# An attention and feed-forward kernel: all parts written without loops, six mask tiles of 64 on VectorE, and a quarter of the value product moved between two transposes

**Profiler page.** The page is one execution under the profiler, slowest core; times in us unless marked ns, Lnnn a source line. Parts: engine busy times, 40 slices in busy tenths (PEclk is TensorE's granted clock), DMA queues, the critical chain, the costliest instruction groups (busy, mean ns, idle before and its releaser), DMA issues.

```text
span 2021.9 us, 35826 instructions
## 1 busy us (share of the span) xinstructions
PE 1848.3 (91%) x11736; PEld 1382.2 (68%) x11736; DVE 1025.4 (51%) x2378; ACT 794.4 (39%) x1720; POOL 913.0 (45%) x729
## 2 busy tenths in 40 slices
PE   6999994798999999999788999999999989999998
PEld 5888882455555555555476877777777777877787
DVE  5555553788878778778653322424124241242411
ACT  3222222688878778788431211213112121121200
POOL 0112115899999999999312222131221312213121
PEclk9999996899999999999888999999999999999999
DMA  8787877535325334431322464454535545355453
GB/s 275 259 308 263 299 258 252 184 127 188 107 87 191 122 108 149 146 127 43 133 90 78 145 205 129 157 183 152 175 126 162 182 155 168 125 166 182 130 194 119
DMA packets 196374, 336.13 MB, mean 166 GB/s; under 512 B 10353, under 2 KB 51953, under 8 KB 196209
## 3 DMA queue, kind: packets, MB, share of 16 engines
q1 hardware_dynamic: 191856, 317.11, 47.3%
q0 software_dynamic: 4352, 16.78, 2.3%
HBM read 266.74 MB, written 67.11 MB: 165 GB/s over the span
## 4 chain that ended last, share of the span: by engine, by line
PE 40%; DVE 5%; ACT 4%; issue 2%; DVEq 0%; POOL 0%; ACTq 0%
PE n_ps_h L1384 15%; PE n_ps_y L1403 13%; PE n_ps_m L1320 9%; PE n_ps_y L1320 2%; PE n_ps_m L1314 1%; DVE n_w L1092 1%; ACT n_g_f L1274 1%; DVE n_sel L1101 1%; DVE n_hl L1115 1%; ACT L1274 1%; ACT L1258 1%; ACT L1255 1%; DVE n_w L1096 0%; DVE n_w L1089 0%; ACT n_u L1255 0%
## 5 line engine op out<-in xcount | busy, mean ns | idle before, releaser
L622 POOL TENSOR_TENSOR a_t_s<-a_pos,a_bias_t 128x512 f32<-128x512 f32 x488 | 604.2, 1276 | 18.9 <-PE a_ps_t L665 18.4
L1001 POOL TENSOR_TENSOR n_g_l<-n_g_f,n_g_h 128x512 fp32r<-128x512 f32 x128 | 184.3, 1440 | 694.0 <-DVE n_g_h L1174 694.0
L799 ACT ACTIVATE a_t_s<-a_t_s,a_nmax 128x512 f32<-128x512 f32 x512 | 364.3, 716 | 42.6 <-DVE a_nmax L744 42.6
L744 DVE CUSTOM_DVE_ANT_0 a_t_s<-a_ps_s,a_t_s 128x512 f32<-128x512 f32 x488 | 309.2, 688 | 126.2 <-PE a_ps_s L654 90.0
L1384 PE MATMUL n_ps_h<-n_zT_h,n_w 128*128 128x512 f32 x1024 | 348.1, 402 | 12.4 <-issue 10.3
L665 PEld LDWEIGHTS a_ps_t<-ident,a_t_s 128*128 128x128 f32 x2048 | 229.4, 146 | 152.6 <-issue 102.3
L1174 DVE CAST n_g_h<-n_g_f 128x512 fp32r<-128x512 f32 x128 | 54.6, 426 | 533.7 <-ACT n_g_f L1274 533.7
L1403 PE MATMUL n_ps_y<-n_w,n_g_h 128*128 128x512 f32 x1024 | 316.0, 390 | 0.0
L665 PE MATMUL a_ps_t<-ident,a_t_s 128*128 128x128 f32 x2048 | 290.6, 287 | 23.8 <-ACT a_pT L786 23.8
L1274 ACT ACTIVATE n_g_f<-n_ps_h 128x512 f32<-128x512 f32 x128 | 75.8, 598 | 565.7 <-PE n_ps_h L1384 565.6
L1384 PEld LDWEIGHTS n_ps_h<-n_zT_h,n_w 128*128 128x128 f32 x1024 | 199.4, 195 | 55.7 <-issue 11.0
(11 more groups left out here) (160 smaller groups left out, 2451.8 us busy)
## 6 DMA issues: line engine op xcount, KB each, us to landing
n_w<-wf_d SPq DMA_DIRECT2D x256, 512.0 KB, 4.2
a_pos<-pos_d SPq DMA_DIRECT2D x32, 1024.0 KB, 5.8
a_bias_t<-in_bias POOLq DMA_DIRECT2D x16, 1024.0 KB, 7.5
p_c_raw<-in_ctxT SPq DMA_DIRECT2D x8, 1024.0 KB, 7.2
p_x_raw<-in_x SPq DMA_DIRECT2D x8, 1024.0 KB, 9.3
p_m_raw<-in_mask SPq DMA_DIRECT2D x8, 1024.0 KB, 11.5
k_d<-p_k_s SPq DMA_DIRECT2D x8, 1024.0 KB, 10.7
pos_d<-p_pos SPq DMA_DIRECT2D x8, 1024.0 KB, 9.4
```

The lines of the kernel that those rows point to most:

```text
L622: pool.tensor_tensor(out=t_s[:, j % NN, i, :], in0=pos[:, b, qt, :], in1=bias_t[:, i, qt, :], op=ALU.subtract).then_inc(nbm_pool, 1)
L744: dve.tensor_tensor_reduce(t_s[:, j % NN, i, :], ps_s[:, i, :], added, 1.0, 3.0e38, ALU.add, ALU.min, nmax[:, j % NN, i:i + 1]).then_inc(s ...
L799: act.activation(t_s[:, j % NN, i, :], t_s[:, j % NN, i, :], ACT.Exp, scale=-1.0, bias=nmax[:, j % NN, i:i + 1], accum_out=total[:, j // 2 ...
L1001: pool.tensor_tensor(out=g_l[:, f % NG, :], in0=g_f[:, f % NG, :], in1=g_h[:, f % NG, :].bitcast(F32), op=ALU.subtract).then_inc(g_low, 1)
```

**Timings so far.**

| | us |
|---|---|
| median of three runs | 2020.8 |
| the profiled execution, own time | 2023.7 |
| its span | 2021.9 |
| TensorE busy in it | 1848.3 (91%) |
| GpSimd busy | 913.0 (45%) |
| VectorE busy | 1025.4 (51%) |
| ScalarE busy | 794.4 (39%) |

**Task.**

```python
def _L0_xattn_ref(Q, K, V, mask, attn_bias, Wq, bq, Wk, bk, Wv, bv, Wo, bo):
    q = _split_heads(Q @ Wq.T + bq); k = _split_heads(K @ Wk.T + bk); v = _split_heads(V @ Wv.T + bv)
    scores = jnp.einsum('bhqd,bhkd->bhqk', q, k) / jnp.sqrt(jnp.float32(DK))
    scores = jnp.where(mask == 0, jnp.float32(-1000000000.0), scores)
    scores = scores + attn_bias                       # one bias of 512x512 per head
    probs = jax.nn.softmax(scores, axis=-1)
    out = jnp.einsum('bhqk,bhkd->bhqd', probs, v)
    return out.transpose(0, 2, 1, 3).reshape(...) @ Wo.T + bo

def _L0_ffn_ref(x, ...):
    r = jnp.clip(_layernorm(x_flat, ln_g, ln_b) @ router_W.T + router_b, -TAU, TAU)
    phi, idx = jax.lax.top_k(jax.nn.softplus(r), 8)   # 256 candidates
    Z = phi / (sum(phi) + EPS) * jnp.tanh(sum(phi))
    dyn = ((x . unit(raw_U)[idx]) * Z) @ unit(raw_V)[idx] * gamma
    static = gelu(x_flat @ W1.T) @ W2.T
    return static + dyn

x = x + _L0_xattn_ref(_layernorm(x), ctx, ctx, mask, bias, ...)
x = x + _L0_ffn_ref(_layernorm(x), ...)
```

**Change tried.** Every loop is written out: `project`'s over seven batches, `attend`'s over seven rounds (and the one that issues its loads), and `blend`'s over three pairs of batches. Counters that were computed from a loop register become constants. In `attend` the steps in which VectorE takes the fourth tile itself go from 1, 5, 9 to 1, 3, 5, 7, 9, 11 of each 16, so GpSimd makes 58 of 64 tiles. In the even steps the third quarter of the value product goes ahead of the turning of tiles 2 and 3; the fourth stays behind.

```diff
--- before.py
+++ after.py
@@ -104,9 +104,7 @@
 def walk_rounds(eng, step, last, steps, rounds):
 
 
-    for j in range(steps):
-        step(0, j, True)
-    with eng.Fori(1, rounds) as g:
+    for g in range(rounds):
         for j in range(steps):
             step(g, j, True)
     for j in range(last):
@@ -183,9 +181,8 @@
 
         def walk(eng, body):
 
-            with eng.Fori(0, B - 1) as b:
-                body(b, True)
-            body(B - 1, False)
+            for b in range(B):
+                body(b, b < B - 1)
 
         block = ctx.enter_context(nc.Block())
 
@@ -465,7 +462,7 @@
     HALF = S // 2
 
     BANK = (0, 1, 0, 2)
-    DVE_NBM = (1, GQ + 1, 2 * GQ + 1)
+    DVE_NBM = (1, 3, 5, 7, 9, 11)
     with ExitStack() as ctx:
         def sb(name, shape, dt=F32):
             return ctx.enter_context(nc.sbuf_tensor("a_" + name, shape, dt))
@@ -588,7 +585,7 @@
             sp.dma_start(kept.x1[:, 1, NL:2 * NL, :], tokens(rawV)).then_inc(kept.lat_in, 16)
             sp.dma_start(kept.bo_r[:, :], bo.rearrange("(a n) -> a n", a=1).broadcast_to([P, D])).then_inc(kept.bo_in, 16)
             round_of(0, True)
-            with sp.Fori(1, ROUNDS - 1) as g:
+            for g in range(1, ROUNDS - 1):
                 round_of(g, False)
             sp.wait_ge(weighed, 2 * NT * NG * (ROUNDS - 1))
             load_v(ROUNDS - 1, NG - 1)
@@ -696,15 +693,16 @@
                     turn(at, 1)
                 if ended := half_end(g, j, 2):
                     spread(ended)
+                if older := half_end(g, j, 3):
+                    weigh(older, 2)
                 if at:
                     turn(at, 2)
                     turn(at, 3)
-                if at := half_end(g, j, 2):
-                    weigh(at, 0)
-                    weigh(at, 1)
-                if at := half_end(g, j, 3):
-                    weigh(at, 2)
-                    weigh(at, 3)
+                if ended:
+                    weigh(ended, 0)
+                    weigh(ended, 1)
+                if older:
+                    weigh(older, 3)
 
             walk(pe, step, 3)
 
@@ -894,11 +892,8 @@
 
         def walk(eng, body):
 
-            body(0, 0, True)
-            with eng.Fori(0, B // 2 - 1) as r:
-                body(2 * r + 1, 1, True)
-                body(2 * r + 2, 0, True)
-            body(B - 1, 1, False)
+            for b in range(B):
+                body(b, b % 2, b < B - 1)
 
         def block_before(b, f, lag):
```

**Outcome.** Faster: a run takes 3.2% less time than it did.

The changed kernel takes 1955.4 us (median of four runs, 1953.2 to 1959.9), the kernel before 2021.15 us in the same comparison. The ratio is 0.968, with an interval of 0.966 to 0.970: 65.7 us faster. The forecast was 1971 us, 1955 to 1990. The profiled execution took 1953.2 us, with a span of 1951.4 us.

The account below looks back on a forecast made before the run. It took GpSimd to set attention's end, with TensorE also near its limit there and alone at its limit in blend. Attention 35 us, blend 14 and projection 1 made 50 us less: 1971 us, between 1955 and 1990.

Parts of the forecast that it names:

- TensorE loses 6.5 us at each of six jumps in attention, 38 us: Attention: 69 matmuls missing per loop jump at 0.096 us, about 6.5 us; writing out six jumps gives about 38 us.
- GpSimd sets the end of attention, so only 30 to 40 us of the 43 can be gained there: Attention: GpSimd, near its limit, sets the end and allows some 30 to 40 us.
- the 43: Attention, TensorE's side: 38 us from jumps and 18 from the moved quarter, less 13 for masks, make 43 us less.
- The sum for it: Attention, GpSimd's side: 24 of 488 tiles fewer at 1.24 us, 30 us, plus some of its 19 us idle time.
- The moved quarter gives 18 us: Attention: the value product's third quarter fills TensorE's wait for ScalarE's copy, 11.6 us in 400, about 18 us over the part.
- Each masked tile costs TensorE 0.54 us, 13 us for 24: Attention: each tile VectorE masks costs TensorE 0.54 us before the next scores; 24 more cost 13 us.
- Attention gives 35 us: Attention as a whole: 35 us less, taken from the 30 to 40 us that GpSimd allows.
- Blend gives 14 us and projection 1 us: Blend: two jumps at 7 us each (32 matmuls at 0.217 us), 14 us; projection: hardly any gap at its jumps, 1 us.
- The rival, that long straight code stalls in fetching instructions, 2060 us: TensorE: a 5 us fetch gap and fallen clock every 40 us, about 2060 us; slower by over 0.2% had chance 0.04.

**Why the prediction was right in its time and wrong about the limit.**

The main cause of the gain is that the jumps of the loops are gone; the six masks come second, and they are what let all of the jumps' time be gained. With straight code alone the kernel before goes from 2020.2 to 1980.7 us. With attention's loop alone put back into the changed kernel it is 39.4 us slower, with blend's loop alone 19.7 us slower.

**TensorE loses 6.5 us at each of six jumps in attention, 38 us.** Right where TensorE sets the pace. Putting that loop back into the changed kernel cost 39.4 us, 6.6 us a jump: 27.2 us of idle time in six waits for its own instructions, and most of the rest at a low clock behind them (a granted clock of 0.50 to 0.57 for 4 us costs about 2 us). In the kernel before, a jump stretched its two steps by only 5.4 us, 32 us in all. The forecast had counted 69 matmuls fewer in the window with a jump than in the one before it; in the changed kernel, without a jump, the same window still has 11 fewer (520 against 531), and the 58 that are left make about 5.6 us. So the size of this term is partly luck. The Trainium skill, "Runtime: NRT & Kernel Launch", section "Instruction fetch mechanics", says that a taken branch to instructions outside the fetched window must wait for them to be fetched. The idle spans of 4.4 to 5.0 us agree with it; no run here separates the fetch from other work of a jump.

**GpSimd sets the end of attention, so only 30 to 40 us of the 43 can be gained there.** This is the step that failed. With six masks TensorE and its chain through VectorE set the pace: each round takes 73.3 us in the same pattern of 4.26, 4.78 and 4.91 to 4.97 us, and putting the quarter of the value product back, which touches TensorE's order alone, made the kernel 11.6 us slower. Relieving GpSimd further did not help: with eight masks it waited 38.0 us for TensorE and the kernel was 20.7 us slower. With six, GpSimd only just keeps up, with 3.1 us of waits for TensorE. With three masks GpSimd does set the pace: 1980.5 us with the quarter moved and 1980.7 without. The change passes from the one limit to the other, and GpSimd did not set the pace of the result. The sum for it had also counted its idle time as little to gain: from its first to its last tile GpSimd needed 43.5 us less, 28 us of it in tiles and 15 us in waits that it no longer has.

**The moved quarter gives 18 us.** Mis-sized. It gives 11.6 us with six masks and nothing with three. TensorE waited for ScalarE's copy in 0.3 us pieces, but an even step shortens by only 0.18 us (4.44 to 4.26), while the waits of its weight loads for VectorE's row minima grow from 11.6 to 33.9 us between 400 and 900 us.

**Each masked tile costs TensorE 0.54 us, 13 us for 24.** Mis-sized, and the wrong quantity. The wait behind a masked step is 0.54 us, but it is a wait of weight loads, which run beside the matmuls; a masked odd step is only 0.14 to 0.19 us longer than an unmasked one, some 4 us in all. In an even step a mask costs about 0.65 us: a kernel with eight masks, four of them in even steps, took 1976.1 us, 20.7 more than with six.

**Attention gives 35 us.** Measured between its first score product and its last transpose it gave 47.0 us. Along the order straight code, masks, quarter, that is 21.8 + 14.3 + 10.9 us. Of the 14.3 us, 6 come in the first round, and no term of the sum held them: a VectorE subtraction of two SBUF tensors took 7.55 us before, behind a run of GpSimd's tiles, and 2.33 us after. It took 6.9 to 7.6 us in the three kernels with three masks and 2.3 to 2.5 us in the five with six or eight. No run changed the subtraction alone, so this share is read from the traces. Of the 12 us missed in attention, 8 are the cap that the limit of GpSimd put on TensorE's 43 us; the rest are sizes that partly cancel.

**Blend gives 14 us and projection 1 us.** Blend gave 19.7 us in the traces, and the kernel was 19.7 us slower with its loop put back. The two batches with a jump are 8.2 and 7.6 us shorter, where 7 was taken; the last 3 to 4 us lie in batches without a jump back, and these come and go by luck: the same blend code took 1016.8 us in the trace with eight masks and 1026.2 us in the one with straight code alone, with single batches between 121.1 and 123.0 us. Projection gave 3.8 us in the one pair of traces; other straight-code kernels reached their first score product 1.1 to 3.8 us before the old one; what makes them differ stays open.

**The rival, that long straight code stalls in fetching instructions, 2060 us.** It did not happen. In the changed kernel TensorE's matmuls have no wait for their own instructions in attention (0 us from 400 to 900 us, where before they had 16.2 us in five). The price was not worked out soundly either: a gap of 5 us every 40 us over the whole kernel would be some 245 us, and 2060 us fits about 16 such gaps, attention alone.

In all, 1971 us was forecast and 1955.4 measured, 0.4 us inside the lower edge of the range, less than the four runs differ, so that it fell inside is luck. The direction and the large term, the jumps, held; the limit that was named in attention was the wrong one.

**What to carry to other kernels.**

Here two engines were both above 95% busy, and the jumps stopped only one of them. What they cost depended on which one set the pace: 39 us with GpSimd relieved and 22 us without, so the two changes are worth more together than apart. The lengths of successive steps told who paced (repeating lengths: the chain of TensorE and VectorE; drifting ones: GpSimd, once its lead was used up), where busy shares did not. Extra work for VectorE belongs into the steps in which TensorE, which sets the pace, has most to do of its own: the same mask tile cost about 0.15 us in an odd step and 0.65 us in an even one.

**What the hardware showed.**

A VectorE operation with two inputs in SBUF can be held behind a whole run of GpSimd tiles: the 128x2048 subtraction asked at 376.97 us in the kernel before and ended 2.15 us after the end of a run of them, passing several ends of tiles at which it did not go first. The two other kernels with three masks show the same, with 6.9 and 7.3 us. Where GpSimd paused, it took 2.3 to 2.5 us. The kernel with eight masks is an exception: it asked at 375.18 us, just before a GpSimd tile ended, and went first, in 2.32 us, while the next tile took 3.33 us. What decides the turn stays open; no run took the subtraction away.

The same short wait of TensorE sometimes lowers its clock and sometimes does not. Timeline of TensorE in the changed kernel at the same point of two batches, then the windows from there on:

```profile
1237.90 1.09 PE L1309 MATMUL n_ps_m<-ident,n_hl 128*128 128x128 f32 x8 [1.89 <-DVE n_hl L1110]
...
1481.75 1.09 PE L1309 MATMUL n_ps_m<-ident,n_hl 128*128 128x128 f32 x8 [1.90 <-DVE n_hl L1110]
```

```profile
1238.00:1243.00 5.00, 5.00 (x20) 4.10 (x21) 1.47 (x3) 1.08 (x2) 1.28 (x1) 0.66 0.87 293
...
1483.00:1488.00 5.00, 5.00 (x24) 4.12 (x23) 1.72 (x3) 1.19 (x3) 1.62 (x2) 1.00 0.79 291
```

The granted clock was 0.66 behind one wait and full behind the other, and the batch behind the first took 122.7 us, the one behind the second 121.1. That is 1.6 us a batch that came and went between kernels with the same blend code, and the part of blend's gain outside its jumps is of this size.
